# A pre-norm decoder layer: five up products, the gating logits and six weight splits of the FFN placed among the last cross-attention quads

## The chip, the core and the metric

The kernel runs on one core of a Trainium2 chip. TensorE (PE) multiplies, ScalarE (ACT), VectorE (DVE) and GpSimd (POOL) work between the products, SyncE (SP) issues most transfers. Each engine runs its own program in order, and semaphores tie the engines together. The metric is the device time of one execution in microseconds (us). Runs of the kernel before lie between 935.48 and 938.57 us, with a median of 937.71.

## What is computed

One decoder layer on x of 16 x 128 tokens of width 256, all in float32:

```python
x = x + self_attention(layernorm(x))             # 16 heads of 64
x = x + cross_attention(layernorm(x), ctx, mask) # 16 heads of 16, context of 128 tokens
xf = layernorm(x)                                # 2048 tokens
logits = xf @ gate_w.T + gate_b                  # 8 experts
g = max(softmax(rmsnorm(logits) * rms_w / 0.5)); norm_g = g / (g + 1e-6)
h = gelu(einsum('nd,edh->neh', xf, w1) + b1)     # 8 experts x 512 hidden, all of them for each token
y = einsum('neh,ehd->ned', h, w2) + b2
out = x + (y * norm_g[:, None, None]).sum(axis=1)
```

## The kernel before

The 2048 tokens go in four groups of 512. Phase 0 is self-attention of all groups, phase 1 cross-attention, phase 2 the FFN. To keep float32 accuracy each operand is split in two float32r halves: `hi`, a rounded copy that ACT or POOL writes, and `lo`, the rest, that DVE or POOL writes. `three` (L487) then multiplies hi x hi, hi x lo and lo x hi into one bank of PSUM. There are eight banks: A0, A1, S0, S1, T, O, Y0, Y1.

**Attention.** A group has 16 quads (four pairs of head and batch). A quad goes through the engines in this order: `scores` (PE, bank S0 or S1), `row_max` (DVE), `exp_probs` (ACT, four exponentials), `row_inverse` (DVE), `normalise` (POOL), `transpose_probs` (PE, into the one bank T), `probs_hi` (ACT) and `probs_low` (DVE) into one of two buffers PT, `probs_v` (PE, the product with V, into the one bank O), and, each second quad, an evacuation of O to `oraw` by DVE or ACT. Each eighth quad is split by POOL (`out_hi`, `out_low`), and `project_out` multiplies by the output weights into Y0 and Y1. `add_residual` (DVE) adds Y to x.

**What sets the order.** `run` (L311) goes through slots. In each slot an engine does the steps that its order list names (PE_ORDER to POOL_ORDER), each for the quad that the step's lag gives, and at the end of the slot an extra function, if the engine has one. So the quads are pipelined over several slots. The last call, `run(order, does, 2, 0, ..., DRAIN)`, is the drain: 20 slots in which the last group's cross-attention is finished. In drain slot n PE takes the score product of quad n+5 (until n = 10), the transposition of quad n+2 (until 13) and the product with V of quad n (until 15). The last output projection stands in slots 17 and 18. The drain also prepares group 0 of the FFN: `transpose_tokens` (L651) transposes its normalised tokens into A1 and A0 in slots 3 and 4, and ACT and DVE split them to XT.

**FFN.** An expert's 512 hidden units are four of 32 steps m. `up(g, m)` multiplies XT by 128 columns of w1 into bank H[m % 4] (six matmuls), ACT applies GELU to `probs[:, m % 4]` and writes hi to PT[m % 2], DVE writes lo, and `down(g, m)` multiplies by w2 into Y0 and Y1 (twelve matmuls). Down products lag two steps behind up products. `logits` (16 small matmuls into T) stands after up 1. The expert weights of a step, 256 KB, come by DMA (SP, L428) into one of four buffers `wst` and are split into the arena by `expert_hi` (ACT, L828) and `expert_lo` (DVE, `sub_lo` at L880). Four of them (LEAD) stand in the drain's slots 16 to 19, one in a slot; the other 28 in the steps of group 0, four ahead. The arena is shared: pieces 0 to 3 lie where V of group 2 was, pieces 4 and on where the stacked keys of group 3 lie. Groups 0 to 2 run in a loop on PE, the last one behind it.

Lines that matter: L565 and L577 the score product, L585 `transpose_probs`, L490 every three-part product, L803 exp, L811 `probs_hi`, L880 every `sub_lo`, L822 and L999 the evacuation of O, L1194 `normalise`, L1210 and L1216 the split of the output, L1008 `add_residual`, L856 and L860 GELU and the hi of a step.

Of the kernel before, what the change touches and what calls it, by code (L numbers as in the profile page):

```python
# [11 lines left out]
ACT = mybir.ActivationFunctionType  # L12
# [5 lines left out]
GROUPS = 4  # L18
# [65 lines left out]
def build(nc, x, ctxT, mask, pieces, gateT, biases, rows, out):  # L84
    with ExitStack() as ctx:
# [78 lines left out]

        A0, A1, S0, S1, T, O, Y0, Y1 = (bank(n) for n in ("A0", "A1", "S0", "S1", "T", "O", "Y0", "Y1"))
        S, Y = (S0, S1), (Y0, Y1)
        H = (S0, S1, A0, A1)


        x_in = [sem("x_in0"), sem("x_in")]  # L170
# [94 lines left out]
        def steps(name, ph, g, v, lag=0):  # L265


            v -= lag
            if name == "quad":
                q = v - SCORES[ph]  # L270
                return [(q,)] if 0 <= q < QUADS else []
            if name in ("qk", "v"):
                if ph == 0:
                    j = v - XT_AT - 1
                    return [(j, BOTH)] if 0 <= j < 16 else []
                jobs = (QK1 if name == "qk" else V1)[g > 0]
                return [jobs[v]] if v in jobs else []
            if name in ("qk_out", "v_out", "qk_last", "v_last"):

                own = name.endswith("last")  # L280
                done = [j for j, halves in steps(name.split("_")[0], ph, g, v if own else v - 1)
                        if 1 in halves]
                return [(j,) for j in done if own == (ph == 0 and j == 15)]
            if name == "proj":
                q = v - SCORES[ph]
                if ph == 0:
                    return [(q // 2, (2 * (q % 2), 2 * (q % 2) + 1))] if 0 <= q < QUADS else []
                return {8: [(0, (0, 1))], 9: [(0, (2, 3))], 16: [(1, (0, 1))],
                        17: [(1, (2, 3))]}.get(q, [])
            if name in ("residual", "bias"):  # L290
                at = QUADS - 1 if ph == 0 else RESIDUAL1[g == GROUPS - 1]
                if name == "residual":
                    return [()] if v - SCORES[ph] == at else []
                part = v - SCORES[ph] - at - ((2, 0)[g == GROUPS - 1] if ph == 1 else 1)
                return [(part,)] if 0 <= part < 2 else []
            ahead = ph == 2 or ph == 1 and g > 0
            if name in ("stats", "norm"):
                tiles = (STATS1 if name == "stats" else NORM1)[ahead]
                return [(tiles[v],)] if v in tiles else []
            if name == "aggr":  # L300
                return [()] if v == AGGR1[ahead] else []
            if name in ("xt0", "xt1"):
                k = int(name[2])
                return [()] if v == (XT1[g > 0][k] if ph == 1 else XT_AT + k) else []
            if name in ("xt0_out", "xt1_out"):
                return steps(name[:3], ph, g, v - (ph == 1 and g > 0))
            if name == "ctx":
                return [(g + 1, v - 11)] if ph == 1 and g + 1 < GROUPS and 11 <= v < 15 else []
            raise ValueError(name)
# [23 lines left out]

        DRAIN = 20
        TURN = 8
        LEAD = 4

        def v2(g, lo, job):

# [146 lines left out]
        def _(pe):  # L486
# [182 lines left out]
            attentions(pe, PE_ORDER, {  # L669
                "scores": scores, "transpose": transpose_probs, "pv": probs_v, "proj": project_out,  # L670
                "qk": project_qk, "v": project_v,
                "xt0": lambda ph, g: transpose_group(ph, g, 0),
                "xt1": lambda ph, g: transpose_group(ph, g, 1)})

            def up(g, m):

                pe.wait_ge(act_done, nth(MSTEP_F4, 2, g, m - 4))
# [22 lines left out]
            def logits(g):  # L700
# [7 lines left out]
                                       start=i == 0, stop=i == 3)  # L708
                mm.then_inc(lg_ps, 1)

            def experts(g):
                last = isinstance(g, int) and g == GROUPS - 1
                for m in range(MCH + 2):
                    if m == MCH - 1 and not last:

                        transpose_tokens(2, g + 1, (T, O), ((lg_v, g * LGV + 1), None))
                    if m < MCH:
                        up(g, m)
                    if m == 1:
                        logits(g)  # L720
                    if m >= 2:
                        down(g, m - 2)

            with pe.Fori(0, GROUPS - 1) as g:
                experts(g)
            experts(GROUPS - 1)

# [2 lines left out]
        def _(act):  # L730
# [94 lines left out]
            def expert_hi(m):  # L825
                at = m * 2 * PIECE
                act.wait_ge(w_in[m % 4], 16 * ((N1 + N2 + m) // 4 + 1))
                act.activation(arena[:, at:at + PIECE], wst[:, m % 4, :], ACT.Copy).then_inc(e_hi, 1)  # L828

            def weights(ph, g, n):  # L830
                if ph == 2 and DRAIN - LEAD <= n < DRAIN:
                    if n == DRAIN - LEAD:

                        act.wait_ge(pv_ps, nth(SLOT_F2, 1, GROUPS - 1, QUADS - 1))
                    expert_hi(n - DRAIN + LEAD)
# [15 lines left out]
            def experts(g):  # L851
                last = isinstance(g, int) and g == GROUPS - 1
                for m in range(MCH):
                    act.wait_ge(f1_ps, nth(MSTEP, 2, g, m))
                    act.wait_ge(h_lo, nth(MSTEP_F4, 2, g, m - 4))
                    act.activation(probs[:, m % 4, :], H[m % 4][:, :], ACT.Gelu,  # L856
                                   bias=bias[:, B1 + m:B1 + m + 1]).then_inc(act_done, 1)
# [20 lines left out]
        def _(dve):  # L878
# [144 lines left out]
            def xt_low(ph, g, k):  # L1023
                tokens_lo(ph, g, (A1, A0), (k,))

            def expert_lo(m):
                at = m * 2 * PIECE
                dve.wait_ge(e_hi, m + 1)
                sub_lo(arena[:, at + PIECE:at + 2 * PIECE], wst[:, m % 4, :], arena[:, at:at + PIECE],
                       e_split)  # L1030

            def weights(ph, g, n):
                if ph == 2 and DRAIN - LEAD <= n < DRAIN:
                    expert_lo(n - DRAIN + LEAD)
                if ph == 0 and isinstance(g, int):

                    late = weight_slots(n) if n < 8 else weight_slots(n - 1) if n > 8 else ()
# [97 lines left out]
            def experts(g):  # L1135
                last = isinstance(g, int) and g == GROUPS - 1
                for m in range(MCH):
                    dve.wait_ge(h_hi, nth(MSTEP, 2, g, m))
                    sub_lo(PT[:, m % 2, 1, :], probs[:, m % 4, :], PT[:, m % 2, 0, :], h_lo)
# [6 lines left out]
                    if not last:  # L1146
# [4 lines left out]
                            ln_stats(2, g + 1, m - 20)  # L1151
                        if m == 24:
                            ln_finish(2, g + 1)
                        if m == 28:
                            ln_apply(2, g + 1, range(TILES))
                if not last:
                    tokens_lo(2, g + 1, (T, O))
# [185 lines left out]
```

## Time and profile before

| What | Value |
|---|---|
| Three runs | 938.57, 935.48, 937.71 us |
| The profiled execution | 937.62 us, span 935.8 us |
| PE busy | 866.5 us, 93% of the span |
| ACT, DVE, POOL busy | 630.3, 569.1, 291.6 us |
| Chain that ended last | PE 64%, DVE 15%, ACT 13%, issue 5% |

Busy time says how much of the span an engine worked, and not whether its work set the end. For that the timeline is read stage by stage: a row gives the start, the duration, and in brackets the idle time ahead of it and what ended it. Matmuls are pipelined, so a row's duration is longer than the distance to the next row's start, which is what PE takes for it. The drain lies between about 517 and 557 us, the FFN from there to the end.

### The profile page before, as it was taken

What the parts mean: (1) busy time and instruction counts of PE and PEld (TensorE: products, weight loads), DVE (VectorE), ACT (ScalarE), POOL (GpSimd) and SP (SyncE); (2) the same over time, 40 slices, a digit from 0 to 9 for tenths busy, and PEclk for the clock granted to TensorE, in tenths of its full rate; (3) what the DMA queues carried; (4) which work ended last, traced back from release to release, by engine and by line L of the source; (5) the groups of instructions that cost most, each with busy time, mean ns of one, the idle gap of its engine ahead of it and who ended that gap; (6) DMA issues with size and microseconds to landing.
All of it is one profiled execution on the core that took longest, in us unless ns stands there. A gap on an engine that the chain in (4) does not pass through costs nothing.

```text
span 935.8 us, 18382 instructions
## 1 busy us (share of the span) xinstructions
PE 866.5 (93%) x6274; PEld 782.3 (84%) x6274; DVE 569.1 (61%) x1172; ACT 630.3 (67%) x1764; POOL 291.6 (31%) x342
## 2 busy tenths in 40 slices
PE   4899999999999987899999879999999999999997
PEld 3788888889888876788888769999999999999996
DVE  4798888788878875677878755454223422342223
ACT  3897788788778864798989856765454445444543
POOL 2254454445445566655746540000000000000000
PEclk9999999999999999799999999999999999999999
DMA  6300000000000005665446113320000000000000
GB/s 207 122 31 18 1 1 1 0 0 0 0 0 0 1 1 137 144 160 113 142 86 171 45 35 102 95 87 6 17 0 0 8 15 0 0 14 9 1 1 22
DMA packets 21770, 41.98 MB, mean 45 GB/s; under 512 B 3144, under 2 KB 3152, under 8 KB 21712
## 3 DMA queue, kind: packets, MB, share of 16 engines
q1 hardware_dynamic: 21120, 40.91, 16.0%
q8 instruction: 32, 0.52, 0.3%
q10 hardware_dynamic: 592, 0.34, 0.2%
q14 instruction: 26, 0.21, 0.1%
HBM read 30.75 MB, written 10.49 MB: 44 GB/s over the span
## 4 chain that ended last, share of the span: by engine, by line
PE 64%; DVE 15%; ACT 13%; issue 5%; DMA 2%; POOL 1%; SPq 1%; DVEq 0%; ACTq 0%; POOLq 0%
PE Y L490 23%; PE A L490 20%; PE S L490 12%; ACT probs L803 7%; PE T L585 3%; DVE PT L880 3%; DVE nm L971 2%; DVE arena L940 2%; DVE oraw L990 2%; PE O L490 2%; PE O L602 1%; DVE arena L880 1%; ACT opart L817 1%; ACT PT L811 1%; DVE st L884 1%
## 5 line engine op out<-in xcount | busy, mean ns | idle before, releaser
L880 DVE TENSOR_TENSOR PT<-probs,PT 128x512 fp32r<-128x512 f32 x128 | 89.7, 701 | 230.9 <-ACT PT L860 230.9
L490 PE MATMUL A<-XT,arena 128*128 128x512 f32 x816 | 217.9, 401 | 6.3 <-DVE arena L940 5.3
L803 ACT ACTIVATE probs<-S,nm 128x128 f32<-128x128 f32 x512 | 181.5, 371 | 45.9 <-DVE nm L971 44.2
L490 PEld LDWEIGHTS Y<-arena,PT 128*128 128x128 f32 x1536 | 200.3, 191 | 11.0 <-DVE PT L880 1.1
L490 PE MATMUL Y<-arena,PT 128*128 128x256 f32 x1536 | 204.0, 283 | 0.3
L1194 POOL TENSOR_TENSOR probs<-probs,rinv 128x512 f32<-128x512 f32 x128 | 133.4, 1042 | 208.4 <-DVE rinv L976 208.3
L490 PEld LDWEIGHTS A<-XT,arena 128*128 128x128 f32 x816 | 144.7, 190 | 36.7 <-DVE arena L940 12.3
L860 ACT ACTIVATE PT<-probs 128x512 fp32r<-128x512 f32 x128 | 80.8, 631 | 90.7 <-PE Y L490 90.2
L803 ACT ACTIVATION_READ_ACCUMULATOR probs<-S,nm 128x1 f32 x512 | 107.4, 210 | 0.0
L880 DVE TENSOR_TENSOR PT<-T,PT 128x512 fp32r<-128x512 f32 x128 | 87.5, 684 | 25.0 <-ACT PT L811 22.8
L971 DVE TENSOR_REDUCE nm<-S 128x4 f32<-128x512 f32 x128 | 87.8, 686 | 18.0 <-PE S L490 10.5
L490 PE MATMUL S<-XT,arena 128*128 128x512 f32 x384 | 98.7, 394 | 0.0
L811 ACT ACTIVATE PT<-T 128x512 fp32r<-128x512 f32 x128 | 76.9, 601 | 23.7 <-PE T L585 21.1
L585 PE MATMUL T<-ident,probs 128*128 128x128 f32 x512 | 80.8, 281 | 5.3 <-DVE PT L880 3.4
L490 PEld LDWEIGHTS S<-XT,arena 128*128 128x128 f32 x384 | 68.7, 190 | 11.5
L490 PE MATMUL Y<-arena 128*128 128x256 f32 x480 | 72.0, 287 | 3.6 <-POOL arena L1216 3.6
L856 ACT ACTIVATE probs<-S,bias 128x512 f32<-128x512 f32 x64 | 44.0, 688 | 42.5 <-PE S L490 42.4
L490 PE MATMUL O<-PT,arena 128*32 128x128 f32 x768 | 60.2, 228 | 12.8 <-ACT oraw L822 7.3
L856 ACT ACTIVATE probs<-A,bias 128x512 f32<-128x512 f32 x64 | 44.0, 687 | 41.6 <-PE A L490 41.6
L990 DVE SCALAR_TENSOR_TENSOR oraw<-O,bias,opart 64x256 f32<-64x256 f32 x128 | 61.0, 477 | 16.5 <-ACT opart L817 14.9
L585 PEld LDWEIGHTS T<-ident,probs 128*128 128x128 f32 x512 | 57.3, 143 | 12.6 <-issue 6.7
L490 PEld LDWEIGHTS Y<-arena 128*128 128x128 f32 x480 | 64.3, 194 | 4.1 <-POOL arena L1216 3.9
(106 smaller groups left out, 1300.9 us busy)
## 6 DMA issues: line engine op xcount, KB each, us to landing
wst<-in_pieces SPq DMA_DIRECT2D x52, 256.0 KB, 2.7
stage<-arena SPq DMA_DIRECT2D x32, 256.0 KB, 2.3
arena<-stage SPq DMA_DIRECT2D x48, 128.0 KB, 4.1
arena<-stage SPq DMA_DIRECT2D x24, 256.0 KB, 3.9
xs<-in_x SPq DMA_DIRECT2D x4, 512.0 KB, 5.8
craw<-in_ctxT SPq DMA_DIRECT2D x4, 512.0 KB, 4.6
out<-craw SPq DMA_DIRECT2D x4, 512.0 KB, 2.6
rowc<-in_rows ACTq DMA_DIRECT2D x1, 264.0 KB, 5.5
```

The source lines that it names most:

```text
L490: mm = pe.matmul(acc, lhs[a], rhs[b], start=first and i == 0, stop=last and i == 2, skip_group_check=shared)
L585: mm = pe.transpose(T[:, u * P:(u + 1) * P], probs[:, n % 4, u * P:(u + 1) * P], ident[:, :])
L602: pe.matmul(O[:, u * P:(u + 1) * P], v4.rearrange("p s c -> p (s c)"), PT[:, n % 2, 0, u * P:(u + 1) * P], start=True, stop=False, skip_gr ...
L803: last = act.activation(probs[:, n % 4, u * P:(u + 1) * P], S[n % 2][:, u * P:(u + 1) * P], ACT.Exp, bias=nm[:, n % 4, u:u + 1], accum_out ...
L811: act.activation(PT[:, n % 2, 0, :], T[:, :], ACT.Copy).then_inc(pt_hi, 1)
L856: act.activation(probs[:, m % 4, :], H[m % 4][:, :], ACT.Gelu, bias=bias[:, B1 + m:B1 + m + 1]).then_inc(act_done, 1)
L860: act.activation(PT[:, m % 2, 0, :], probs[:, m % 4, :], ACT.Copy).then_inc(h_hi, 1)
L880: dve.tensor_tensor(out_, src, hi.bitcast(F32), ALU.subtract).then_inc(sem_, 1)
L940: last = dve.scalar_tensor_tensor(K[rows_, c % 2, 1, :, h, :], bank[rows_, :].rearrange("p (b c) -> p b c", b=TILES), bias[rows_, BK1 + c: ...
L971: dve.tensor_reduce(nm[:, n % 4, :], s3, axis=AX.X, op=ALU.max, negate=True).then_inc(maxed, 1)
L990: last = dve.scalar_tensor_tensor(oraw[h * DH1:(h + 1) * DH1, n % 2, 0:256].rearrange("p (b c) -> p b c", b=2), o4[:, :, h, :], bias[0:DH1 ...
L1194: pool.tensor_tensor(p3, p3, rinv[:, n % 4, :].unsqueeze(2).to_broadcast([P, 4, P]), ALU.mult).then_inc(normed, 1)
```

## The change

It moves work of FFN group 0 into the drain. `up` 0 to 3 stand at the end of PE's slots 11 to 14, `logits` and `up` 4 in slot 16, ahead of the last projection. H begins with A0 and A1, which are free once XT is split, so that up 2 and 3 wait for the exponentials of quads 14 and 15 to leave S0 and S1. In group 0 the down products lag four steps instead of two; the other groups keep two. Group 0 leaves the PE loop and stands ahead of it. Six weight splits instead of four are in the drain, in slots 4 to 7, 12 and 13. GELU of steps 0 and 1 stands in ACT's slot 14, their lo part in DVE's slot 17, ahead of the residual. The tokens of group 0 are transposed one slot earlier, in slots 2 and 3, and evacuated in slots 3 and 4 as before. The normalisation for the next group moves from step 28 to 26 on DVE.

```diff
-        H = (S0, S1, A0, A1)
+        H = (A0, A1, S0, S1)
...
-                return [()] if v == (XT1[g > 0][k] if ph == 1 else XT_AT + k) else []
+                return [()] if v == (XT_AT + k if ph == 0 else XT1[ahead][k]) else []
             if name in ("xt0_out", "xt1_out"):
-                return steps(name[:3], ph, g, v - (ph == 1 and g > 0))
+                return steps(name[:3], ph, g, v - ahead)
...
-        LEAD = 4
+        FIRST_EXPERTS = (4, 5, 6, 7, 12, 13)
+        LEAD = len(FIRST_EXPERTS)
+        UP_AHEAD = {11: (0,), 12: (1,), 13: (2,), 14: (3,), 16: (4,)}
+        GELU_AHEAD = (0, 1)
+        LOW_AHEAD = (0, 1)
...
+            def experts_ahead(ph, g, n):
+                if ph == 2:
+                    if n == 16:
+                        pe.wait_ge(pt_lo, nth(SLOT_F1, 1, GROUPS - 1, QUADS - 1))
+                        logits(0)
+                    for m in UP_AHEAD.get(n, ()):
+                        if m in (2, 3):
+                            pe.wait_ge(exped, nth(SLOT_F2, 1, GROUPS - 1, QUADS - 4 + m))
+                        up(0, m)
...
             def experts(g):
+                first = isinstance(g, int) and g == 0
                 last = isinstance(g, int) and g == GROUPS - 1
-                for m in range(MCH + 2):
+                lag = 4 if first else 2
+                for m in range(5 if first else 0, MCH + lag):
...
-                    if m == 1:
+                    if m == 1 and not first:
                         logits(g)
-                    if m >= 2:
-                        down(g, m - 2)
-
-            with pe.Fori(0, GROUPS - 1) as g:
+                    if m == 5 and first:
+                        down(g, 0)
+                    if m >= lag:
+                        down(g, m - lag)
+
+            experts(0)
+            with pe.Fori(1, GROUPS - 1) as g:
...
+                if ph == 2 and n == 14:
+                    for m in GELU_AHEAD:
+                        hidden(0, m)
+                if ph == 2 and n in FIRST_EXPERTS:
+                    m = FIRST_EXPERTS.index(n)
...
+                    expert_hi(m)
...
-                if ph == 2 and DRAIN - LEAD <= n < DRAIN:
-                    expert_lo(n - DRAIN + LEAD)
+                if ph == 2 and n in FIRST_EXPERTS:
+                    expert_lo(FIRST_EXPERTS.index(n))
+                if ph == 2 and n == 17:
+                    for m in LOW_AHEAD:
+                        hidden_lo(0, m)
...
-                        if m == 28:
+                        if m == 26:
                             ln_apply(2, g + 1, range(TILES))
```

PE, from the transposition of quad 13 to the first down product, before. `T<-ident,probs` is a transposition, `O<-PT,arena` the product with V, `Y<-arena` the output projection, a bank with `<-XT,arena` an up product.

```order
L585 MATMUL T<-ident,probs 128x128 x4
L490 MATMUL O<-PT,arena 32x128 x12
L585 MATMUL T<-ident,probs 128x128 x4
L490 MATMUL O<-PT,arena 32x128 x12
L585 MATMUL T<-ident,probs 128x128 x4
L490 MATMUL O<-PT,arena 32x128 x24
L490 MATMUL Y0<-arena 128x256 x6
L490 MATMUL Y1<-arena 128x256 x6
```

The same place on PE in the changed kernel:

```order
L494 MATMUL A0<-XT,arena 128x512 x6
L494 MATMUL O<-PT,arena 32x128 x12
L589 MATMUL T<-ident,probs 128x128 x4
L494 MATMUL A1<-XT,arena 128x512 x6
L494 MATMUL O<-PT,arena 32x128 x12
L589 MATMUL T<-ident,probs 128x128 x4
L494 MATMUL S0<-XT,arena 128x512 x6
L494 MATMUL O<-PT,arena 32x128 x12
L494 MATMUL S1<-XT,arena 128x512 x6
L494 MATMUL O<-PT,arena 32x128 x12
L703 MATMUL T<-gate,XT 128x16 x16
L494 MATMUL A0<-XT,arena 128x512 x6
```

Four up products stand between the last transpositions and the last products with V, and the logits and the fifth up product between the last of these and the projection, which follows.

DVE in slots 4 and 5, from the split of XT on, before. `arena<-wst` is a weight split, `rinv` the inverse, `PT<-T` the lo part of a quad, `oraw` the evacuation of O, `nm` the maximum.

```order
L914 TENSOR_TENSOR XT<-A0,XT 128x512
L976 RECIPROCAL rinv<-rsum 128x4
L880 TENSOR_TENSOR PT<-T,PT 128x512
L999 TENSOR_SCALAR oraw<-O,bias 32x512
L971 TENSOR_REDUCE nm<-S0 128x4
```

The same place on DVE in the changed kernel:

```order
L945 TENSOR_TENSOR XT<-A0,XT 128x512
L911 TENSOR_TENSOR arena<-wst,arena 128x512
L1007 RECIPROCAL rinv<-rsum 128x4
L911 TENSOR_TENSOR PT<-T,PT 128x512
L1030 TENSOR_SCALAR oraw<-O,bias 32x512
L1002 TENSOR_REDUCE nm<-S0 128x4
L911 TENSOR_TENSOR arena<-wst,arena 128x512
```

A weight split closes each of the slots, and the next slot's inverse and lo part stand behind it. On ACT the hi part of the split closes the slot likewise, behind the exponentials.

## Rows read from the trace of the kernel before

**Rows 1.** Windows: PE, PEld, DVE, ACT, POOL busy; granted clock; DMA share; GB/s.

```profile
540.00:550.00 10.00, 6.77 (x74) 5.72 (x72) 5.09 (x9) 5.81 (x21) 4.37 (x5) 1.00 0.01 2
550.00:560.00 10.00, 6.62 (x36) 5.96 (x37) 5.16 (x7) 5.21 (x8) 3.51 (x3) 0.83 0.19 52
```

**Rows 2.** PE timeline, drain's end and FFN's start: start, duration, instructions, idle before.

```profile
543.21 0.63 PE L585 MATMUL T<-ident,probs 128*128 128x128 f32 x4 [0.79 <-DVE PT L880]
...
545.93 0.63 PE L585 MATMUL T<-ident,probs 128*128 128x128 f32 x4 [0.47 <-DVE PT L880]
546.32 0.96 PE L490 MATMUL O<-PT,arena 128*32 128x128 f32 x12
548.07 0.63 PE L585 MATMUL T<-ident,probs 128*128 128x128 f32 x4 [0.79 <-DVE PT L880]
...
550.11 0.91 PE L490 MATMUL O<-PT,arena 128*32 128x128 f32 x12 [0.39 <-DVE PT L880]
554.29 2.93 PE L490 MATMUL Y<-arena 128*128 128x256 f32 x12 [3.27 <-POOL arena L1216]
557.02 3.21 PE L490 MATMUL S<-XT,arena 128*128 128x512 f32 x12
560.06 1.85 PE L705 MATMUL T<-gate,XT 128*128 128x16 f32 x16
561.77 1.65 PE L490 MATMUL A<-XT,arena 128*128 128x512 f32 x6
...
564.69 1.55 PE L490 MATMUL A<-XT,arena 128*128 128x512 f32 x6
566.08 1.59 PE L490 MATMUL Y<-arena,PT 128*128 128x256 f32 x12
567.51 1.55 PE L490 MATMUL S<-XT,arena 128*128 128x512 f32 x6
```

**Rows 3.** Windows of one microsecond in the last projection, columns as in rows 1.

```profile
556.00:557.00 1.00, 1.00 (x6) 1.00 (x6) 0.00 (x0) 0.00 (x0) 0.00 (x0) 0.50 0.71 234
```

**Rows 4.** PE timeline, drain slots 3 and 4: tokens' transposition, then a quad's.

```profile
523.08 0.60 PE L651 MATMUL A<-ident,xn 128*128 128x128 f32 x4
523.52 0.63 PE L585 MATMUL T<-ident,probs 128*128 128x128 f32 x4
```

**Rows 5.** ACT timeline of the drain: hi parts of quads 6, 7, 9, then its end.

```profile
527.59 0.64 ACT L811 ACTIVATE PT<-T 128x512 fp32r<-128x512 f32 x1
...
529.94 0.60 ACT L811 ACTIVATE PT<-T 128x512 fp32r<-128x512 f32 x1 [0.31 <-PE T L585]
...
534.82 0.60 ACT L811 ACTIVATE PT<-T 128x512 fp32r<-128x512 f32 x1
...
551.05 0.68 ACT L822 ACTIVATE oraw<-O,bias 32x512 f32<-32x512 f32 x1 [1.72 <-PE O L490]
551.75 2.19 ACT L828 ACTIVATE arena<-wst 128x512 fp32r<-128x512 f32 x4
553.96 1.28 ACT L856 ACT_TABLE_LOAD   x1
```

**Rows 6.** DVE timeline: weight splits and the last residual.

```profile
552.41 2.36 DVE L880 TENSOR_TENSOR arena<-wst,arena 128x512 fp32r<-128x512 f32 x2 [2.36 <-ACT arena L828]
557.26 1.29 DVE L1008 TENSOR_TENSOR xs<-Y,xs 128x512 f32<-128x512 f32 x2 [2.48 <-PE Y L490]
...
562.46 0.68 DVE L880 TENSOR_TENSOR arena<-wst,arena 128x512 fp32r<-128x512 f32 x1
```

**Rows 7.** POOL timeline: the low part of the last output split.

```profile
552.61 1.62 POOL L1216 TENSOR_TENSOR arena<-oraw,arena 128x512 fp32r<-128x512 f32 x1
```

**Rows 8.** PE timeline where FFN group 0 ends: three down products, then group 1.

```profile
645.92 4.81 PE L490 MATMUL Y<-arena,PT 128*128 128x256 f32 x36
650.56 2.91 PE L490 MATMUL S<-XT,arena 128*128 128x512 f32 x12
```

**Rows 9.** SP timeline: issues of the expert weights.

```profile
513.24 65.45 SPq L428 DMA_DIRECT2D wst<-in_pieces  x15
```

More of the change, by code:

```diff
@@ L268, in steps @@
             v -= lag
+            ahead = ph == 2 or ph == 1 and g > 0
             if name == "quad":
@@ L295, in steps @@
                 return [(part,)] if 0 <= part < 2 else []
-            ahead = ph == 2 or ph == 1 and g > 0
             if name in ("stats", "norm"):
@@ L668, in _ @@
             mm.then_inc(b2_ps, 1)
[L669 to L673, printed above, removed]
             def up(g, m):
@@ L709, in logits @@
                 mm.then_inc(lg_ps, 1)
+            def experts_ahead(ph, g, n):
[7 more added lines that the diff above has]
+                        up(0, m)
+            attentions(pe, PE_ORDER, {
+                "slot": experts_ahead,
+                "scores": scores, "transpose": transpose_probs, "pv": probs_v, "proj": project_out,
+                "qk": project_qk, "v": project_v,
+                "xt0": lambda ph, g: transpose_group(ph, g, 0),
+                "xt1": lambda ph, g: transpose_group(ph, g, 1)})
             def experts(g):
+                first = isinstance(g, int) and g == 0
                 last = isinstance(g, int) and g == GROUPS - 1
-                for m in range(MCH + 2):
+                lag = 4 if first else 2
+                for m in range(5 if first else 0, MCH + lag):
                     if m == MCH - 1 and not last:
@@ L828, in expert_hi, with hidden @@
                 act.activation(arena[:, at:at + PIECE], wst[:, m % 4, :], ACT.Copy).then_inc(e_hi, 1)
-            def weights(ph, g, n):
-                if ph == 2 and DRAIN - LEAD <= n < DRAIN:
-                    if n == DRAIN - LEAD:
-                        act.wait_ge(pv_ps, nth(SLOT_F2, 1, GROUPS - 1, QUADS - 1))
-                    expert_hi(n - DRAIN + LEAD)
+            def hidden(g, m):
+                act.wait_ge(f1_ps, nth(MSTEP, 2, g, m))
+                act.wait_ge(h_lo, nth(MSTEP_F4, 2, g, m - 4))
+                act.activation(probs[:, m % 4, :], H[m % 4][:, :], ACT.Gelu,
+                               bias=bias[:, B1 + m:B1 + m + 1]).then_inc(act_done, 1)
+            def weights(ph, g, n):
+                if ph == 2 and n == 14:
[3 more added lines that the diff above has]
+                    m = FIRST_EXPERTS.index(n)
+                    if m == 0:
+                        act.wait_ge(pv_ps, nth(SLOT_F2, 1, GROUPS - 2, QUADS - 1))
+                    if m == 4:
+                        act.wait_ge(scores_ps, nth(SLOT, 1, GROUPS - 1, QUADS - 1))
+                    expert_hi(m)
                 if ph == 0 and isinstance(g, int):
@@ L853, in experts @@
                 for m in range(MCH):
[L854 to L857, printed above, removed]
+                    if not (isinstance(g, int) and g == 0 and m in GELU_AHEAD):
+                        hidden(g, m)
                     act.wait_ge(act_done, nth(MSTEP_F4, 2, g, m))
@@ L1024, in xt_low, with hidden_lo @@
                 tokens_lo(ph, g, (A1, A0), (k,))
+            def hidden_lo(g, m):
+                dve.wait_ge(h_hi, nth(MSTEP, 2, g, m))
+                sub_lo(PT[:, m % 2, 1, :], probs[:, m % 4, :], PT[:, m % 2, 0, :], h_lo)
             def expert_lo(m):
@@ L1032, in weights @@
             def weights(ph, g, n):
-                if ph == 2 and DRAIN - LEAD <= n < DRAIN:
-                    expert_lo(n - DRAIN + LEAD)
+                if ph == 2 and n in FIRST_EXPERTS:
[3 more added lines that the diff above has]
+                        hidden_lo(0, m)
                 if ph == 0 and isinstance(g, int):
@@ L1137, in experts @@
                 for m in range(MCH):
-                    dve.wait_ge(h_hi, nth(MSTEP, 2, g, m))
-                    sub_lo(PT[:, m % 2, 1, :], probs[:, m % 4, :], PT[:, m % 2, 0, :], h_lo)
+                    if not (isinstance(g, int) and g == 0 and m in LOW_AHEAD):
+                        hidden_lo(g, m)
                     if isinstance(g, int) and g == 0 and m + LEAD < MCH:
```

## Prediction, made before the changed kernel was run

> **What bounds the kernel now.** I read the windows first, then PE's timeline from the drain into the FFN, then the other engines where PE waits. From 561.77 on PE's rows follow each other with no idle time in brackets, an up product each 1.39 us (564.69 to 566.08) [rows 2]: the FFN is bound by PE alone, and what leaves its PE queue is time gained. Ahead of it PE is not the bound. It is busy 6.77 us of the ten from 540, and 6.62 of the ten from 550 [rows 1]. In the drain's last slots a transposition waits for the lo part of the quad before it (there is one bank T), and the loop transposition, hi, lo, transposition takes 2.14 us (545.93 to 548.07) [rows 2]. After the last product with V (550.11) the chain goes through ACT's evacuation and POOL's split [rows 5, 7], and PE stands idle for 3.27 us until 554.29 [rows 2]. The projection then runs at a granted clock of 0.50, which is 1.2 GHz [rows 3]: 2.73 us to the next row, where twelve matmuls of the same shape take 1.43 later (566.08 to 567.51). So the drain has idle PE time at its end, and the change puts work there.
>
> **Part 1, what leaves the stretch after the drain.** Before, from the projection's start to the first matmul of up 2 PE takes 561.77 - 554.29 = 7.48 us: the projection, ups 0 and 1 (3.04) and the logits (1.71) [rows 2]. Ups 2 to 4 are three more of 1.39, 4.17. To reach the state in which up 5 and all down products are left PE needs 7.48 + 4.17 = 11.65 us after the projection starts. In the changed kernel the projection alone is left there, 1.43 us if PE, now busy ahead of it, has its full clock. Gain 10.22 us, were the projection to start when it does now. It does not.
>
> **Part 2, the splits in slots 4 to 7.** Before, four weight splits ran after the last evacuation, beside the chain, for nothing [rows 5, 6]. Now four close slots 4 to 7, in which ACT has hardly any time: the hi parts of quads 6, 7 and 9 stand at 527.59, 529.94 and 534.82, three slots in 7.23 us, with 0.31 idle ahead of the second [rows 5]. A split costs ACT 0.55 (2.19 for four) and DVE 0.68 where it runs alone [rows 5, 6]. The lo part waits for the hi part, and the next slot's inverse and lo part wait behind it on DVE. Least price: ACT's time alone, 4 x 0.55 less the 0.31 idle, 1.9 us. Most: both in series each time, 4 x 1.23 = 4.9. Walking the rows slot by slot I get 1.1 for the first (DVE waits, then its split delays the next lo part), about 0.6 for each of the three others, where the wait of DVE overlaps ACT's own delay: 2.95 us later at the transposition of slot 8. I take this, nearer to the lower end.
>
> **Part 3, the tokens' transposition.** In slot 2 four transpositions now stand ahead of that slot's quad, 0.44 us (523.08 to 523.52) [rows 4]. ACT works without a gap behind that quad, so the 0.44 is passed on; what slot 4 is relieved of is covered by ACT. The sum of delay ahead of slot 11 is 3.4 us.
>
> **Part 4, the ups between the last quads.** In the times of before, to which the 3.4 is added. A transposition takes PE 0.39, a product with V about 0.8 of its row's 0.91 [rows 2]. Slot 11: up 0 behind the transposition of 543.21 ends at 545.0, the product with V then ends at 545.8, and the next transposition is ready at 545.93 as before: hidden. Slot 12: up 1 from 546.32 to 547.7, V to 548.5, so the transposition of 548.07 comes at 548.5: 0.43 late. Slots 13 and 14: 0.4 for it, up 2 to 550.3, V to 551.1, up 3 to 552.45, and only then the last product with V, before at 550.11: 2.34 late. Its operands are ready earlier: transposition, hi and lo part and a weight split between end by 550.8. Bounds: 0 if the loop hid all of them, 4 x 1.39 = 5.56 if none. Slot 16: logits and up 4 take 1.71 + 1.39 = 3.10 us, in the 3.27 that the evacuation and POOL's split take anyway [rows 2]. Two GELUs and their table load (1.28) lie on ACT between the last hi part and this evacuation, where ACT idles 1.72 now and 2.34 more then [rows 5]: hidden. The projection starts 3.4 + 2.34 = 5.74 us later than before.
>
> **Part 5, what is late next.** Down 0 follows one up product after the projection and needs Y free. The residual took from 557.26 to 558.55, that is until 1.5 after the projection's last issue, against 1.39 for up 5 [rows 2, 6]: 0.2 us. At the end of group 0 the last down products stand alone. Now three of them take 4.64 (645.92 to 650.56) for 3 x 1.43: one wait of 0.3 for the lo part [rows 8]. With a lag of four there are five, with two such waits: 0.3 more. The other moves cost nothing: the order of banks, the normalisation at step 26 (DVE waits most of a step in the FFN), the straight code of group 0, and the splits in slots 12 and 13, which fit in the loop's 2.14.
>
> **The sum.** 11.65 - 1.43 - 5.74 - 0.2 - 0.3 = 3.98 us gained. The profiled execution took 937.62 (the median of the runs is 937.71, 0.1 more): 937.62 - 3.98 = 933.64, so **933.6 us**. With Part 2 at its ends it is 932.6 to 935.6; with Part 4 also moved by 0.9 us, half of what ups 2 and 3 leave open, 931.7 to 936.
>
> **Rivals.** *The splits hide.* If DVE's wait for the hi part overlaps all of ACT's delay and the ups use the later loop's slack, Part 2 is 1.9 and Part 4 about 1.0: 931.2. For it: ACT and DVE are busy about half of the ten from 540 [rows 1]. Against: the gapless slots before [rows 5].
>
> *The port.* Two weight splits on DVE took 2.36 us together while POOL ran the low part of the output, 1.18 each, against 0.68 alone [rows 6, 7]. In slots 4 to 7 POOL normalises a quad in each slot, so if each split meets that work, 4 x 0.5 = 2.0 us are added: 935.6, no change that a measurement shows. Against: the normalisation starts with the slot's inverse and the split closes the slot, so that they miss each other in my walk. The Trainium skill, page "SBUF — State Buffer", section "Who interferes with whom", states that a VectorE instruction with two SBUF inputs contends with a GpSimd instruction that reads SBUF, and speaks against putting these splits here. The trace agrees with it, 1.18 against 0.68; the sum goes without it, since in the walk the two do not meet.
>
> *The clock, slower than before.* The granted clock fell to 0.50 after PE had idled 3.27 us and stayed there through the projection [rows 2, 3]. Slots 6 to 9 grow to some 2.9 us with about 2 us of PE work. If the lower clock were granted there and held through slots 11 to 16, PE's work between the transposition of slot 11 and the projection, 556.6 - 543.2 = 13.4 us in my walk, would take up to twice as long. From 4.0 us lost, 8 us at half clock, the change is a loss: 941 for half of the stretch, 947 for all. Against: the ten from 540 have PE busy only 6.77 and the clock at 1.00 [rows 1].
>
> *It doesn't do what it says.* If an up product waits for its weights, the transposition and the product with V behind it in PE's queue wait too, and the gain is given back: 937.6. Against: the first weights are issued from 513.24 [rows 9], some 14 us ahead of their split in slot 4.
>
> **How the numbers follow.** A measurement of this kernel can tell about 0.3%, 2.8 us, from no change, so faster is below 934.9 and slower above 940.5. Chances: forecast 0.55, splits hide 0.12, port 0.20, clock 0.07, no effect 0.06. Faster: 0.45 of the forecast's 0.55, all 0.12, and 0.03 of the port's: 0.60. Slower: the clock and 0.02 of bad mixtures: 0.09. The rest, 0.31, is no change. The likeliest case alone spans 931.7 to 936; the range goes down to 931.0, past the hidden splits, and up to 937.2, past the port with half of its cases' spread, and leaves out about 2 in 10.
>
> **What would show it.** Right: PE without a gap over 0.5 us between the last transposition and the FFN, granted clock 1.00 throughout, the projection about 5.7 us later than at 554.29, its twelve matmuls in about 1.5 us, and the transposition of slot 11 about 3.4 us later. Wrong: splits on DVE near 1.2 us (port), a granted clock under 1.00 between 525 and 565 (clock), up products with idle time ahead of them that ends at a weight split, or steps of group 0 longer than the 2.82 us of one up and one down product.

## The result, and the profile after

The changed kernel takes 932.64 us (median of 8 runs, 932.08 to 934.42), the kernel before 937.30 in the same session (8 runs). The medians differ by 4.7 us, the means by 4.3; the ratio of the means is 0.9954 with a 95% interval of 0.9943 to 0.9965. The forecast was 933.6 in a range of 931.0 to 937.2. The profiled execution took 933.01 us, its span is 931.2.

PE's timeline from the transposition of quad 13 into the FFN, changed kernel (columns as in [rows 2]; L589 is the quads' transposition, L494 every three-part product, L703 the logits):

```profile
545.83 0.63 PE L589 MATMUL T<-ident,probs 128*128 128x128 f32 x4 [0.79 <-DVE PT L911]
546.21 1.64 PE L494 MATMUL A<-XT,arena 128*128 128x512 f32 x6
547.68 0.88 PE L494 MATMUL O<-PT,arena 128*32 128x128 f32 x12
548.55 0.63 PE L589 MATMUL T<-ident,probs 128*128 128x128 f32 x4
548.93 1.63 PE L494 MATMUL A<-XT,arena 128*128 128x512 f32 x6
550.40 0.88 PE L494 MATMUL O<-PT,arena 128*32 128x128 f32 x12
551.12 0.60 PE L589 MATMUL T<-ident,probs 128*128 128x128 f32 x4
551.48 1.64 PE L494 MATMUL S<-XT,arena 128*128 128x512 f32 x6
552.95 0.88 PE L494 MATMUL O<-PT,arena 128*32 128x128 f32 x12
553.67 1.60 PE L494 MATMUL S<-XT,arena 128*128 128x512 f32 x6
555.10 0.88 PE L494 MATMUL O<-PT,arena 128*32 128x128 f32 x12
555.82 1.90 PE L703 MATMUL T<-gate,XT 128*128 128x16 f32 x16
557.58 1.63 PE L494 MATMUL A<-XT,arena 128*128 128x512 f32 x6
559.29 1.70 PE L494 MATMUL Y<-arena 128*128 128x256 f32 x12
560.83 1.55 PE L494 MATMUL A<-XT,arena 128*128 128x512 f32 x6
562.46 3.11 PE L494 MATMUL Y<-arena,PT 128*128 128x256 f32 x24
```

Behind the first row no bracket is left. Where PE stood idle ahead of the projection for 3.27 us [rows 2], it now does the logits and up 4, and the projection follows at 559.29. Its twelve matmuls take 1.54 us to the next row instead of 2.73.

No bracket does not mean no wait: matmul ends are modelled, and the distance to the next row shows more. Ups 0 to 3 take 1.43 to 1.47 us to the row behind them, up 4 takes 1.71. The projection needs POOL's low part of the output, which ends at 559.23 (557.58 + 1.65), and starts 0.06 later:

```profile
557.58 1.65 POOL L1254 TENSOR_TENSOR arena<-oraw,arena 128x512 fp32r<-128x512 f32 x1
```

Windows of the changed kernel, columns as in [rows 1]:

```profile
530.00:540.00 10.00, 7.10 (x74) 6.06 (x74) 8.86 (x18) 9.52 (x38) 5.42 (x6) 1.00 0.37 98
540.00:550.00 10.00, 9.21 (x84) 8.30 (x82) 5.81 (x12) 8.05 (x32) 6.99 (x7) 1.00 0.03 10
550.00:560.00 10.00, 9.92 (x83) 8.47 (x82) 4.62 (x6) 6.93 (x11) 2.26 (x2) 1.00 0.17 55
```

In the ten from 540 PE is busy 9.21 us instead of 6.77, in the ten from 550 it is 9.92 instead of 6.62, and the granted clock stays at 1.00, which is 2.4 GHz, where it had been 0.83 on average. In the ten from 530 it is the other way: PE is busy 7.10 us, where it had been 8.94, and ACT 9.52. Most of slots 4 to 7 lies there: DVE does their weight splits at 529.01, 531.77, 533.95 and 537.31.

Half of the edits below change less than the time ahead of the drain varies from one profiled execution to another, 1.5 us. So below, kernels are compared in two ways: by their medians, and by the stretch from a fixed point ahead of all edits to the end of the span. The point is the product with V of quad 1, which waits for the same split of V in every kernel; before and changed:

```profile
517.07 0.88 PE L490 MATMUL O<-PT,arena 128*32 128x128 f32 x12 [1.26 <-DVE arena L880]
```

```profile
517.26 0.88 PE L494 MATMUL O<-PT,arena 128*32 128x128 f32 x12 [1.26 <-DVE arena L911]
```

| Kernel | Point | Span | Stretch | Median, and ratio to before with its interval |
|---|---|---|---|---|
| before | 517.07 | 935.8 | 418.7 | 937.3 to 937.6 in three sessions |
| changed | 517.26 | 931.2 | 413.9 | 932.64, 0.9954 [0.9943, 0.9965] |
| before, splits in slots 4 to 7 | 517.22 | 937.6 | 420.4 | 938.38, 1.0009 [0.9999, 1.0019] |
| before, filler on PE | 515.76 | 932.9 | 417.1 | 935.12, 0.9980 [0.9971, 0.9989] |
| changed, tokens transposed later | 515.78 | 929.3 | 413.5 | 931.12, 0.9936 [0.9923, 0.9949] |
| changed, three ups ahead | 516.89 | 932.2 | 415.3 | 934.04, 0.9960 [0.9947, 0.9973] |
| the same, GELUs behind the evacuation | 515.83 | 930.2 | 414.4 | 933.03, 0.9946 [0.9933, 0.9960] |
| changed, splits in other slots | 517.28 | 929.3 | 412.0 | 929.52, 0.9913 [0.9900, 0.9927] |
| changed, downs catch up | 515.75 | 929.4 | 413.7 | 931.21, 0.9929 [0.9915, 0.9942] |
| changed, three edits together | 516.92 | 928.2 | 411.3 | 929.51, 0.9907 [0.9892, 0.9922] |

In the stretch the change gains 418.7 - 413.9 = 4.8 us.

### The profile page after: what moved, and what is told of

Read it like the earlier page. It is cut to its first block, busy times and chain, and to the rows that moved or that the text cites. A ratio compares the mean times of both kernels' runs of the same rounds, so it can differ in the third digit from the quotient of the medians.

```text
span 931.2 us, 18344 instructions
## 1 busy us (share of the span) xinstructions
PE 864.8 (93%) x6274; PEld 780.8 (84%) x6274; DVE 567.6 (61%) x1172; ACT 627.0 (67%) x1764; POOL 291.7 (31%) x342
## 4 chain that ended last, share of the span: by engine, by line
PE 64%; DVE 15%; ACT 12%; issue 5%; DMA 2%; POOL 1%; SPq 1%; DVEq 0%; ACTq 0%; POOLq 0%
PE Y L494 23%; PE A L494 20%; PE S L494 12%; ACT probs L823 7%; PE T L589 3%; DVE PT L911 3%; PE O L494 2%; DVE nm L1002 2%; DVE arena L971 2%; DVE oraw L1021 2%; PE O L606 1%; DVE arena L911 1%; ACT opart L837 1%; DVE XT L945 1%; PE O L609 1%
## 5 line engine op out<-in xcount | busy, mean ns | idle before, releaser
L494 PE MATMUL A<-XT,arena 128*128 128x512 f32 x816 | 217.7, 402 | 6.9 <-DVE arena L971 5.5
L494 PEld LDWEIGHTS Y<-arena,PT 128*128 128x128 f32 x1536 | 199.9, 191 | 11.4 <-DVE PT L911 1.4
L494 PE MATMUL Y<-arena,PT 128*128 128x256 f32 x1536 | 203.9, 283 | 0.4
L494 PEld LDWEIGHTS A<-XT,arena 128*128 128x128 f32 x816 | 145.5, 191 | 37.3 <-DVE arena L971 12.5
L494 PE MATMUL S<-XT,arena 128*128 128x512 f32 x384 | 99.9, 395 | 0.0
L589 PE MATMUL T<-ident,probs 128*128 128x128 f32 x512 | 80.1, 280 | 5.7 <-DVE PT L911 4.7
L494 PEld LDWEIGHTS S<-XT,arena 128*128 128x128 f32 x384 | 68.0, 189 | 11.3
L494 PE MATMUL Y<-arena 128*128 128x256 f32 x480 | 71.1, 284 | 0.3 <-POOL arena L1254 0.3
L494 PE MATMUL O<-PT,arena 128*32 128x128 f32 x768 | 59.9, 228 | 11.5 <-ACT oraw L842 6.5
L589 PEld LDWEIGHTS T<-ident,probs 128*128 128x128 f32 x512 | 57.0, 142 | 12.4 <-issue 7.8
L494 PE MATMUL A<-arena,XT 128*128 128x256 f32 x384 | 62.0, 297 | 5.7 <-DVE arena L911 3.8
```

The source lines that it names most:

```text
L494: mm = pe.matmul(acc, lhs[a], rhs[b], start=first and i == 0, stop=last and i == 2, skip_group_check=shared)
L589: mm = pe.transpose(T[:, u * P:(u + 1) * P], probs[:, n % 4, u * P:(u + 1) * P], ident[:, :])
```

## The experiments

**Theory and rivals.** The theory is the sum of the prediction: PE work is taken out of the stretch that PE bounds, the projection keeps its clock, and four costs are paid for it: the splits in slots 4 to 7, the tokens' transposition in slot 2, ups 2 and 3 ahead of the last product with V, and the longer tail of down products. The rivals are that the clock alone made the gain, that the splits are free, and that the ups between the quads are hidden whole or not at all.

**The splits alone.** This is the kernel before, with its four splits in slots 4 to 7 on ACT and DVE:

```diff
-                if ph == 2 and DRAIN - LEAD <= n < DRAIN:
-                    if n == DRAIN - LEAD:
+                if ph == 2 and 4 <= n < 4 + LEAD:
+                    if n == 4:
...
-                        act.wait_ge(pv_ps, nth(SLOT_F2, 1, GROUPS - 1, QUADS - 1))
-                    expert_hi(n - DRAIN + LEAD)
+                        act.wait_ge(pv_ps, nth(SLOT_F2, 1, GROUPS - 2, QUADS - 1))
+                    expert_hi(n - 4)
...
-                if ph == 2 and DRAIN - LEAD <= n < DRAIN:
-                    expert_lo(n - DRAIN + LEAD)
+                if ph == 2 and 4 <= n < 4 + LEAD:
+                    expert_lo(n - 4)
```

> The kernel before with one thing changed: its four weight splits stand in drain slots 4 to 7 instead of 16 to 19. No up product is moved. Theory (the splits lengthen these slots, Part 2): the transposition of quad 13 comes about 2.0 us later than before, as in the changed kernel's trace without the 0.4 of the early token transposition; at the end POOL's low part no longer runs beside weight splits and takes 1.27 instead of 1.62, so 1.6 to 2.0 us slower, 938.9 to 939.3 where before is 937.3. Rival (the splits hide in ACT's and DVE's idle time, and the delay in the changed kernel came from something else): 936.9 to 937.3.

PE's timeline (the transposition of quad 13, the projection), then POOL's (the output's low part):

```profile
545.32 0.63 PE L585 MATMUL T<-ident,probs 128*128 128x128 f32 x4 [0.79 <-DVE PT L880]
...
556.03 2.37 PE L490 MATMUL Y<-arena 128*128 128x256 f32 x12 [2.91 <-POOL arena L1216]
```

```profile
554.71 1.26 POOL L1216 TENSOR_TENSOR arena<-oraw,arena 128x512 fp32r<-128x512 f32 x1
```

From the point, quad 13's transposition comes at 28.10 us (545.32 - 517.22); before it was 26.14 (543.21 - 517.07): 2.0 later. POOL's low part takes 1.26 instead of 1.62, so the projection is only 1.6 later, and the stretch is 1.7 longer. The splits cost 2.0 us in these slots, with no up product in the drain. The medians say only 0.9 us more, with an interval from -0.1 to 1.8, less than the 1.6 to 2.0 expected; the twelve runs lie between 936.35 and 940.79. By themselves they do not settle the rival. The rows of the trace do: up to quad 13's transposition nothing but the splits differs, and it is 2.0 later.

**The clock alone.** This is the kernel before, with matmuls into S0 and S1 that nobody reads, in slot 16:

```diff
+            def filler(ph, g, n):
+                if ph == 2 and n == 16:
+                    pe.wait_ge(exped, nth(SLOT_F2, 1, GROUPS - 1, QUADS - 1))
+                    for i in range(10):
+                        pe.matmul(S[i % 2][:, :].rearrange("p (u c) -> p u c", u=4), identr[:, :],
+                                  dropped[:, :].unsqueeze(1).to_broadcast([P, 4, P]),
+                                  start=True, stop=True, skip_group_check=True)
...
-                "scores": scores, "transpose": transpose_probs, "pv": probs_v, "proj": project_out,
+                "slot": filler, "scores": scores, "transpose": transpose_probs, "pv": probs_v, "proj": project_out,
```

> The kernel before with ten filler matmuls of 512 columns into S0 and S1, whose result nobody reads, at the end of PE's slot 16, in the idle time ahead of the last projection. It adds PE work of 2.8 us and moves nothing. Theory: most of the gain is work that leaves the stretch after the drain, and the granted clock gives a smaller share; with PE busy ahead of it the projection has a granted clock of 1.00 and takes about 1.4 instead of 2.7 us, ups 0 and 1 take 2.8 instead of 3.04, so 1.5 us faster, 935.8. Rival A (the clock is the whole of the gain): 932.6. Rival B (the clock does not follow PE's work there): 937.3.

PE's timeline (L673 is the filler):

```profile
549.51 2.53 PE L673 MATMUL S<-dropped,identr 128*128 128x512 f32 x10
552.95 1.70 PE L490 MATMUL Y<-arena 128*128 128x256 f32 x12 [0.91 <-POOL arena L1224]
554.48 2.91 PE L490 MATMUL S<-XT,arena 128*128 128x512 f32 x12
```

A window around the projection (columns as in [rows 1]):

```profile
550.00:555.00 5.00, 4.09 (x24) 3.28 (x23) 2.69 (x3) 3.86 (x6) 2.24 (x2) 1.00 0.25 65
```

The projection starts 37.19 us after the point, where it was 37.22 before, so the filler moved nothing. It runs at a granted clock of 1.00 instead of 0.50 and takes 1.53 us (552.95 to 554.48), ups 0 and 1 take 2.75 (to 557.23) instead of 3.04, and the stretch is 1.6 us shorter. So work that computes nothing gains a third of what the change gains in the stretch, by keeping the granted clock up over the idle time. The other 3.2 us are not the clock, and both rivals fall. The medians say 2.3 us less, with an interval from 1.0 to 2.7.

**The tokens' transposition.** This is the changed kernel, with XT transposed in slots 3 and 4 again:

```diff
-                return [()] if v == (XT_AT + k if ph == 0 else XT1[ahead][k]) else []
+                return [()] if v == (XT1[g > 0][k] if ph == 1 else XT_AT + k) else []
...
-                return steps(name[:3], ph, g, v - ahead)
+                return steps(name[:3], ph, g, v - (ph == 1 and g > 0))
```

> The changed kernel with the tokens of FFN group 0 transposed in slots 3 and 4 again, as before. Theory (Part 3: the four transpositions in slot 2 are passed on whole): the transposition of quad 13 comes 0.4 us earlier, 932.2 where the changed kernel is 932.6. Rival (ACT or DVE takes the 0.4 up elsewhere, or slot 4 now pays it on PE): 932.6.

```profile
543.91 0.63 PE L589 MATMUL T<-ident,probs 128*128 128x128 f32 x4 [0.79 <-DVE PT L911]
```

PE's timeline: 28.13 us lie between the point (515.78) and quad 13's transposition, against 28.57 in the changed kernel: 0.44 less, and the stretch is 0.4 shorter. The four transpositions were passed on whole. The median fell by 1.5, more than that edit gives; 1.5 us is also the difference of the two points.

**Fewer ups in the drain.** This is the changed kernel, with ups 3 and 4 behind the projection and up 2 in slot 16:

```diff
-        UP_AHEAD = {11: (0,), 12: (1,), 13: (2,), 14: (3,), 16: (4,)}
+        UP_AHEAD = {11: (0,), 12: (1,), 16: (2,)}
...
-                for m in range(5 if first else 0, MCH + lag):
+                for m in range(3 if first else 0, MCH + lag):
...
-                    if m == 5 and first:
-                        down(g, 0)
```

> The changed kernel with only three up products in the drain: ups 0 and 1 in slots 11 and 12 as there, up 2 in slot 16 behind the logits; ups 3 and 4 stand behind the projection. Theory (Part 4: of ups 2 and 3 between the quads about 1.9 us reach the last product with V, less than their 2.78): the projection starts about 1.9 us earlier, and 2.78 us of ups stand behind it, while the 0.24 ahead of down 0 vanishes: about 0.6 us slower than the changed kernel, 933.3. Rival A (nothing of ups 2 and 3 is hidden): 932.6 or a little less. Rival B (they were hidden whole and the delay of the last product with V has another cause): 935.4.

PE's and ACT's timelines (L851 GELU, L840 the evacuation of the last quad):

```profile
553.04 0.91 PE L494 MATMUL O<-PT,arena 128*32 128x128 f32 x12 [0.36 <-DVE PT L909]
...
557.81 1.70 PE L494 MATMUL Y<-arena 128*128 128x256 f32 x12 [0.62 <-POOL arena L1252]
```

```profile
553.27 1.26 ACT L851 ACTIVATE probs<-A,bias 128x512 f32<-128x512 f32 x2
554.56 0.68 ACT L840 ACTIVATE oraw<-O,bias 32x512 f32<-32x512 f32 x1
```

The last product with V comes 1.7 us earlier from the point (36.15 against 37.84), near the 1.9 expected, and with that neither rival holds: ups 2 and 3 are hidden to 2.78 - 1.7 = 1.1 us. But the stretch is 1.4 longer, not 0.6: this expectation missed. ACT's rows show why. The product ends at 553.95; the evacuation stands in ACT's queue behind the table load and two GELUs and starts at 554.56, and the projection waits 0.62 again. The GELUs were free in the changed kernel because ups 2 and 3 made that product later.

**The same, with the GELUs behind the evacuation.** The GELUs stand one slot later on ACT:

```diff
-                if ph == 2 and n == 14:
+                if ph == 2 and n == 15:
                     for m in GELU_AHEAD:
```

> The kernel with three up products in the drain (ups 0 and 1 in slots 11 and 12, up 2 in slot 16), with the GELUs of steps 0 and 1 moved from slot 14 to slot 15 on ACT, behind the evacuation of the last quad. In that kernel's trace the table load and two GELUs end at 554.56, 0.6 us after the last product with V, and the evacuation starts there, so that the projection waits 0.62. Theory (the GELUs are hidden only as long as ups 2 and 3 delay that product): the projection 0.5 to 0.6 us earlier and the time 0.5 less, 933.5 where that kernel had 934.0. Rival (POOL's split, which starts behind, sets the projection anyway): 934.0.

ACT's, POOL's and PE's timelines:

```profile
552.93 0.68 ACT L840 ACTIVATE oraw<-O,bias 32x512 f32<-32x512 f32 x1 [2.03 <-PE O L494]
```

```profile
554.49 1.28 POOL L1252 TENSOR_TENSOR arena<-oraw,arena 128x512 fp32r<-128x512 f32 x1
```

```profile
555.96 1.59 PE L494 MATMUL Y<-arena 128*128 128x256 f32 x12
```

The evacuation follows its product at once, 0.57 us earlier from the point than in the run above, as expected. POOL's low part takes 1.28 besides, where it took 1.64, since DVE's lo parts of steps 0 and 1 now come behind it. The projection starts 40.1 us after the point instead of 40.9, with no wait, and the up product ahead of it takes 1.48. That is 1.9 earlier than in the changed kernel, what the run with fewer ups was expected to show. The stretch is 0.9 shorter, not 0.5; the median 1.0. The queue's order on ACT was the missing part, and POOL's shorter low part the rest.

**The splits in other slots.** This is the changed kernel, with its splits in slots where ACT waits for a transposition:

```diff
-        FIRST_EXPERTS = (4, 5, 6, 7, 12, 13)
-        LEAD = len(FIRST_EXPERTS)
+        FIRST_EXPERTS = {1: (0, 1), 2: (2,), 12: (3,), 13: (4,), 14: (5,)}
+        LEAD = 6
...
-                if ph == 2 and n in FIRST_EXPERTS:
-                    m = FIRST_EXPERTS.index(n)
+                for m in FIRST_EXPERTS.get(n, ()) if ph == 2 else ():
...
-                if ph == 2 and n in FIRST_EXPERTS:
-                    expert_lo(FIRST_EXPERTS.index(n))
+                for m in FIRST_EXPERTS.get(n, ()) if ph == 2 else ():
+                    expert_lo(m)
```

> The changed kernel with the six weight splits in other slots: pieces 0 and 1 in slot 1 and piece 2 in slot 2, where ACT waits 1.57 and 0.83 us for a transposition, pieces 3, 4 and 5 in slots 12, 13 and 14. Nothing else is moved. Theory (the four splits in slots 4 to 7 cost 2.0 us because ACT and DVE have no idle time there): from the product with V of quad 1 to the end 1.6 to 2.0 us less than in the changed kernel, 930.6 to 931.0. Rival A (each split costs its time wherever it stands in the drain): 932.6. Rival B (pieces 0 to 2 wait for their transfers, which land 4.9 us after an issue from 513.05, and hold the quads): slower than 932.6.

ACT's timeline in slots 1 and 2, then PE's transposition of quad 13:

```profile
518.12 1.21 ACT L848 ACTIVATE arena<-wst 128x512 fp32r<-128x512 f32 x2
519.87 0.60 ACT L831 ACTIVATE PT<-T 128x512 fp32r<-128x512 f32 x1 [0.54 <-PE T L589]
```

```profile
543.86 0.63 PE L589 MATMUL T<-ident,probs 128*128 128x128 f32 x4 [0.79 <-DVE PT L910]
```

Two splits fit into slot 1 and still leave 0.54 us idle. Quad 13's transposition comes 26.58 after the point, 2.0 earlier than in the changed kernel, and the stretch is 1.9 shorter. The median is 3.1 lower, more than expected. Both rivals fall: the splits cost by their slot, and their transfers were there.

**The tail of down products.** This is the changed kernel, where two extra down products bring the lag of group 0 back to two:

```diff
-                lag = 4 if first else 2
-                for m in range(5 if first else 0, MCH + lag):
+                for m in range(5 if first else 0, MCH + 2):
+                    lag = 2 if not first or m >= 20 else 3 if m >= 12 else 4
...
-                    if m == 5 and first:
-                        down(g, 0)
+                    if m in (5, 12, 20) and first:
+                        down(g, m - lag - 1)
```

> The changed kernel, but in group 0 the down products catch up: one more down product in step 12 and one in step 20, so that their lag is four, then three, then two, and the group ends with three down products alone instead of five. Theory (Part 5: two waits for a lo part at the group's end instead of one, 0.3 us more): 0.34 us less, 932.3, and no wait in steps 12 and 20, as a lo part is ready 1.74 us after the down product two steps before it. Rival (the waits come back in steps 12 and 20): 932.6 or more.

PE's timeline, the changed kernel's end of group 0, then this one's step 12 and end of group 0:

```profile
638.17 8.00 PE L494 MATMUL Y<-arena,PT 128*128 128x256 f32 x60
646.01 2.91 PE L494 MATMUL A<-XT,arena 128*128 128x512 f32 x12
```

```profile
582.21 3.04 PE L494 MATMUL Y<-arena,PT 128*128 128x256 f32 x24
585.09 1.55 PE L494 MATMUL A<-XT,arena 128*128 128x512 f32 x6
...
639.55 4.81 PE L494 MATMUL Y<-arena,PT 128*128 128x256 f32 x36
644.20 2.91 PE L494 MATMUL A<-XT,arena 128*128 128x512 f32 x12
```

Five down products alone take 7.84 us, 0.69 over 5 x 1.43; three take 4.65, 0.36 over. Step 12's two take 2.88, next to no wait, and step 20's the same. The stretch is 0.3 shorter, as expected; the median is 1.4 lower.

**All three together.** The changed kernel has the splits in other slots, the tokens transposed in slots 3 and 4 and the down products catching up, with the edits shown above.

> The changed kernel with three edits together: the splits moved as in the run before the last, the tokens transposed in slots 3 and 4 as in the kernel before, and the down products of group 0 catching up in steps 12 and 20. Theory (the three costs lie one behind the other on the same chain and add): 1.8 + 0.42 + 0.34 = 2.6 us less than the changed kernel, 930.0. Rival (they overlap, since a shorter drain uncovers other waits): 930.6 to 931.

The stretch is 2.7 us shorter than the changed kernel's (411.28 against 413.94), next to the sum of 1.9, 0.4 and 0.3: the costs lie one behind the other. With 929.51 us it is about 8 us faster than the kernel before (ratio 0.9907) and 3 us faster than the changed one; its median is the same as that of the splits moved alone, with intervals that overlap, and only the stretch (411.3 against 412.0) tells the two apart.

## Why the prediction came out as it did

Term by term; the times of the changed kernel are its rows above less the 0.19 us by which its point is later:

| Term | Predicted | Measured |
|---|---|---|
| Projection, left of 11.65 us | 1.43 | 1.54 |
| Part 2, splits in slots 4 to 7 | 2.95 | 2.0 |
| Part 3, tokens' transposition | 0.44 | 0.44 |
| Part 4, ups ahead of the last product with V | 2.34 | 2.37 |
| Projection later, in all | 5.74 | 4.81 |
| Part 5, down 0 waits | 0.2 | 0.24 |
| Part 5, end of group 0 | 0.3 | 0.33 |
| Gain | 3.98 | 4.8 |

11.65 - 1.54 - 4.81 - 0.24 - 0.33 = 4.73, against 4.8 in the stretch. So the moves that the prediction put at nothing cost less than 0.1 us together.

**Part 2 was mis-sized.** The prediction took 2.95 us for the splits at the transposition of slot 8; it was 1.9 there, and 2.0 from slot 9 on. PE's transpositions of quads 6 to 10, which stand in slots 4 to 8, before and changed:

```profile
526.90 0.63 PE L585 MATMUL T<-ident,probs 128*128 128x128 f32 x4 [0.17 <-DVE PT L880]
...
529.27 0.63 PE L585 MATMUL T<-ident,probs 128*128 128x128 f32 x4 [0.51 <-DVE PT L880]
...
531.43 0.63 PE L585 MATMUL T<-ident,probs 128*128 128x128 f32 x4
...
533.57 0.63 PE L585 MATMUL T<-ident,probs 128*128 128x128 f32 x4 [0.27 <-POOL probs L1194]
...
536.29 0.63 PE L585 MATMUL T<-ident,probs 128*128 128x128 f32 x4
```

```profile
527.53 0.63 PE L589 MATMUL T<-ident,probs 128*128 128x128 f32 x4 [0.61 <-DVE PT L911]
...
530.50 0.63 PE L589 MATMUL T<-ident,probs 128*128 128x128 f32 x4 [1.10 <-DVE PT L911]
...
533.26 0.63 PE L589 MATMUL T<-ident,probs 128*128 128x128 f32 x4 [0.59 <-DVE PT L911]
...
535.45 0.63 PE L589 MATMUL T<-ident,probs 128*128 128x128 f32 x4 [0.32 <-DVE PT L911]
...
538.82 0.63 PE L589 MATMUL T<-ident,probs 128*128 128x128 f32 x4 [0.65 <-DVE PT L911]
```

Less the 0.19 of the point, they come 0.44, 1.04, 1.64, 1.69 and 2.34 us later than before. The 0.44 is the tokens' transposition. So the splits of slots 4 to 7 cost 0.60, 0.60, 0.05 and 0.65, and quad 11's transposition behind them (538.71 before, 541.33 changed) is 0.09 later still. The run of the splits alone gives the same steps to 0.01. The second and the fourth are as the prediction had them. The steps that failed are the first slot's 1.1, said to come from DVE waiting for the hi part, and the third slot's 0.6. DVE's weight splits in the changed kernel:

```profile
529.01 0.68 DVE L911 TENSOR_TENSOR arena<-wst,arena 128x512 fp32r<-128x512 f32 x1
...
531.77 0.68 DVE L911 TENSOR_TENSOR arena<-wst,arena 128x512 fp32r<-128x512 f32 x1
...
533.95 0.69 DVE L911 TENSOR_TENSOR arena<-wst,arena 128x512 fp32r<-128x512 f32 x1 [0.24 <-ACT arena L848]
...
537.31 0.69 DVE L911 TENSOR_TENSOR arena<-wst,arena 128x512 fp32r<-128x512 f32 x1 [0.22 <-ACT arena L848]
```

The first two have no bracket: the hi part was ready when DVE came to it (ACT's row of the first, 528.22 + 0.67, ends at 528.89). So the first slot has no wait of DVE in it, and pays only the split's own place in DVE's queue, 0.60 us to the next instruction (529.01 to 529.61); ACT's work on the hi part lies beneath it. The later two wait 0.24 and 0.22 for ACT. In the third slot DVE had stood idle for 0.20 and 0.35 us before, and the split fills that time. That the sum of 2.0 lies next to the prediction's least price of 1.9 is luck: that price was ACT's time, and by these rows DVE's is what was paid in the first two slots. No run moves the two engines' parts separately. The splits moved to other slots show that the price hangs on the slot: 2.0 us in slots 4 to 7, next to nothing where ACT and DVE wait.

**Parts 3, 4 and 5 held**, each against its own run or row, to 0.1 us. Part 4 held slot by slot: from quad 13's transposition to quad 14's it is 2.72 us before and after (up 0 hidden), from quad 14's to quad 15's 2.57 instead of 2.14 (0.43 late, as predicted), and from there to the last product with V 3.98 instead of 2.04. That the GELUs are hidden held too, but the fourth run shows by what: by the delay that ups 2 and 3 make.

**The projection's clock held.** The filler gives its share as 1.6 of 4.8 us.

**The signs.** PE has no gap over 0.5 us, the granted clock is 1.00 and the projection takes 1.54, as the prediction said. Two of its signs missed, both by Part 2's one us: the projection is 4.8 us later and not 5.7, quad 13's transposition 2.4 and not 3.4. Two sums beside the forecast are off by 0.5 and 0.7: the likeliest case ends at 936.5 (935.6 + 0.9), not 936, and the clock's half stretch at 940.3 (933.6 + 6.7), not 941.

**The rivals.** *The port*: all four splits took 0.68 or 0.69, none met the normalisation. It was real at the end of the drain, as before: POOL's low part took 1.65 us beside DVE's lo parts in the changed kernel, and 1.26 where DVE did nothing beside it (the first run). The Trainium skill, page "SBUF — State Buffer", section "Who interferes with whom", states that a VectorE instruction with two SBUF inputs contends with a GpSimd instruction that reads SBUF. The trace agrees at the drain's end, 1.65 against 1.26, and the slots the prediction looked at were not such a place. The prediction misread its price: the two splits of 2.36 us took 0.69 and 1.76, not 1.18 each, so one that meets such work pays 1.07 and not 0.5. Four of them would have been 4.3 us by this estimate, about the whole gain. *The clock*: the granted clock was 1.00 in each ten from 520 to 570. *The splits hide*: it was right that most of the wait for the hi part does not show, and the splits came near its 1.9, but the ups did not come at its 1.0. *No effect*: no up product has idle time ahead of it.

## What to carry to other kernels

Work put into a drain is paid in the slots of the engines that feed it: before moving it, look for the slots in which each of those engines waits, and put the feeding work there, not in the slot where it is due. Idle time of the matrix engine cost twice here, 3.27 us of idle time and then 1.6 us by a granted clock of 0.50 behind it, and filler work that computes nothing shows which share is which. Where an instruction seems hidden, name what hides it: the GELUs, free in the changed kernel, held the evacuation up by 0.6 us once ups 2 and 3, which had covered them, were taken away.

## What was not expected

The time ahead of the drain, where no edit is, differed by up to 1.5 us between profiled executions (the point lies at 515.75 to 517.28), which is more than half of the edits give. Medians of a few runs ranked the edits only roughly, and the stretch from one fixed row to the end came out within 0.5 us of what was expected in all runs but that of the fewer ups. The medians came out 0.5 to 1.1 us below what was expected in seven of the eight runs, and 0.7 above in that one; why they lie lower is not shown.

The half clock can also fall on other work: with the splits moved in the kernel before, the projection took 2.16 us instead of 2.73 (556.03 to 558.19), and ups 0 and 1 took 3.66 instead of 3.04 (to 561.85). In windows of one us the granted clock is 0.50 from 557 to 560 there, and from 555 to 557 in the kernel before. The loss moved from one to the other.
